# Two self attentions and eight experts of a decoder: scores by key issued earlier, dense keys copied later, bias sums added one expert earlier

## What was changed

In both self attentions the first scores by key (0, 0) are issued ahead of the transposes of the second pair's maxima, and the scores by query of four heads q = 1 change their order. In s0 the second half of the keys is transposed into the upper half of bank 7, behind a wait for the copies of the values out of that bank, and ACT copies its 64 dense rows behind the first pair's maxima, where it did so ahead of them. In the experts, the gates of both token tiles lie in 64 columns, so that one transpose and one product replace two and two; the bias sums are added behind expert 4, where it was expert 5.

```diff
-        b2 = sb("b2", [128, D])
+        b2 = sb("b2", [64, T * D])
-        gate = sb("gate", [128, T, D])
-        gateT = sb("gateT", [128, S])
+        gate = sb("gate", [128, T, 32])
+        gateT = sb("gateT", [64, 128])
...
+        def key_bank(L, half):
+
+            b, at = SELF_K[L][half]
+            return bankb(b)[:, at:at + SELF[L]["KG"] // 2 * S]
...
-        SELF_K, SELF_Q = {"s0": (6, 4), "s1": (4, 1)}, (3, 5, 6)
+        SELF_K, SELF_Q = {"s0": ((6, 0), (7, 512)), "s1": ((4, 0), (1, 0))}, (3, 5, 6)
...
                     act.wait_ge(kT_filled.sem, kT_filled.at(L, 2))
-                    act.copy(kdense[64:128, :], bankb(SELF_K[L][1])[64:128, 0:2 * S]).then_inc(kdense_late, 1)
...
                 pair_with_maxima(0)
+                if L == "s0":
+                    act.copy(kdense[64:128, :], key_bank(L, 1)[64:128, :]).then_inc(kdense_late, 1)
                 probabilities(0, 0, 1)
...
-                    act.copy(gateT[:, :], bank(6)[:, 0:S]).then_inc(gateT_ready, 1)
+                    act.copy(gateT[:, :], bank(6)[0:64, 0:128]).then_inc(gateT_ready, 1)
...
-                if e == 5:
+                if e == 4:
 
                     dve.wait_ge(b2_filled, 1)
                     dve.wait_ge(h_used, T * (e + 1))
...
                 for half in range(2):
+                    if half and L == "s0":
+                        pe.wait_ge(v_ready.sem, v_ready.at(L, 2 * T))
                     for g in range(KG // 2):
...
                 scores_by_query(0, 1, (1,))
                 pe.wait_ge(v_ready.sem, v_ready.at(L, 2 * T))
+                if L == "s0":
+                    pe.wait_ge(kdense_ready, 1)
                 pair_with_maxima(0)
+                scores_by_query(1, 1, (0,))
                 scores_by_query(1, 0, (1,))
-                scores_by_query(1, 1, (0,))
+                scores_by_key(0, 0)
+                scores_by_query(1, 1, (1,))
                 copied(BY_KEY)
                 if L == "s0":
-                    pe.wait_ge(kdense_ready, 1)
                     pe.wait_ge(kdense_late, 1)
                 pair_with_maxima(1)
-                scores_by_key(0, 0)
                 scores_by_key(0, 1)
-                scores_by_query(1, 1, (1,))
                 copied(REST)
                 if L == "s0":
                     pe.wait_ge(kz_spread, 4)
...
-                    for t in range(T):
-                        ins = pe.transpose(bank(6)[:, t * 128:t * 128 + 128], gate[:, t, :], col("ident"))
-                    ins.then_inc(gateT_filled, 1)
+                    pe.transpose(bank(6)[0:64, 0:128], flat(gate), col("ident")).then_inc(gateT_filled, 1)
                 if e == 3:
                     pe.wait_ge(gateT_ready, 1)
-                    for t in range(T):
-                        ins = pe.matmul(bank(7)[:, t * D:t * D + D], gateT[:, t * 128:t * 128 + 128], b2[:, :], start=True, stop=True)
-                    ins.then_inc(b2_filled, 1)
+                    pe.matmul(bank(7)[:, 0:T * D], gateT[:, :], b2[:, :], start=True, stop=True).then_inc(b2_filled, 1)
...
-    b2 = np.zeros((128, D), f32)
-    b2[:E] = g["L0_ffn_b2"]
+    b2 = np.zeros((64, T * D), f32)
+    b2[:E, :D] = b2[32:32 + E, D:] = g["L0_ffn_b2"]
```

More of the change, by code:

```diff
@@ L344, in key_block @@
             view = kz[L][W * a:W * a + W, :, :].rearrange("p (g a) s -> p g a s", a=HB)
-            src = bankb(SELF_K[L][half])[W * a:W * a + W, 0:KG // 2 * S].rearrange("p (g s) -> p g s", s=S)
+            src = key_bank(L, half)[W * a:W * a + W, :].rearrange("p (g s) -> p g s", s=S)
             return view[:, groups, a, :], src
@@ L1032, in attention @@
                     dve.wait_ge(kT_filled.sem, kT_filled.at(L, 2))
-                    dve.tensor_copy(kdense[0:64, :], bankb(SELF_K[L][1])[0:64, 0:2 * S]).then_inc(kdense_ready, 1)
+                    dve.tensor_copy(kdense[0:64, :], key_bank(L, 1)[0:64, :]).then_inc(kdense_ready, 1)
                 def queries_with_their_maxima(q):
@@ L1404, in attention @@
                             h = t * kv + (KG // 2 * half + g) * HB
-                            ins = pe.transpose(bankb(SELF_K[L][half])[:, g * S + t * 128:g * S + t * 128 + 128], ks[L][:, h:h + HB, :], identb[:, :])
+                            ins = pe.transpose(key_bank(L, half)[:, g * S + t * 128:g * S + t * 128 + 128], ks[L][:, h:h + HB, :], identb[:, :])
                     ins.then_inc(kT_filled.sem, 1)
```

## The program it belongs to

```python
# "s0": attention with 16 heads of 4 features, ahead of the experts
scores = einsum('bhsk,bhtk->bhst', Q[..., :4], K) / 2
ao = einsum('bhst,bhtv->bhsv', softmax(scores), V)
mla_out = concat([ao, zeros], -1) @ o_w + o_b
# 8 experts, the best 2 of each token
probs = softmax(mla_out @ router_w + router_b)
topw, topi = top_k(probs, 2); topw = topw / (topw.sum(-1) + 1e-8)
combine = sum(one_hot(topi, 8) * topw[..., None], axis=-2)
h1 = gelu(einsum('bsd,edf->ebsf', mla_out, w1) + b1)
h2 = einsum('ebsf,efd->ebsd', h1, w2) + b2
x = x + hs + 0.3 * einsum('bse,ebsd->bsd', combine, h2)   # hs = layernorm(x)
# "s1": attention with 16 query heads on 4 key heads of 8 features
qkt = einsum('brkqa,bkca->brkqc', q5, k) / sqrt(128)
s = einsum('brkqc,bkca->brkqa', softmax(qkt), v)
x = x + s + s @ w_o
```

## Where the time went without the edit

| what | value |
|---|---|
| time, two runs | 113.78 and 115.6 us (median 114.69) |
| the profiled execution's own time | 113.73 us |
| its span, slowest core | 111.9 us (cores 111.4 to 111.9) |
| PE busy | 98.4 us (88%) |
| DVE, ACT, POOL busy | 69.2, 62.7, 40.2 us |
| chain that ended last, by engine | PE 68%, DVE 16%, ACT 8%, issue 4% |
| L1425, scores by query | 32 products, mean 381 ns |
| L1463, scores by key | 64 products, mean 274 ns |
| L717, exponentials | 32, mean 602 ns |
| L1049, maxima of four heads | 12, mean 1224 ns |
| L1043, maxima of a pair | 8, mean 690 ns |

### Profiler output for the unedited kernel

The page is one execution under the profiler, slowest core; times in us unless marked ns, Lnnn a source line. Parts: engine busy times, 40 slices in busy tenths (PEclk is TensorE's granted clock), DMA queues, the critical chain, the costliest instruction groups (busy, mean ns, idle before and its releaser), DMA issues.

```text
span 111.9 us, 2234 instructions; the slowest of 8 cores (111.4 to 111.9 us)
## 1 busy us (share of the span) xinstructions
PE 98.4 (88%) x807; PEld 61.0 (55%) x807; DVE 69.2 (62%) x217; ACT 62.7 (56%) x154; POOL 40.2 (36%) x81
## 2 busy tenths in 40 slices
PE   5997998888769999999999989578999889989991
PEld 2574862445433244478999975414445357445591
DVE  0788477746699994244394286789962646846411
ACT  4146164443477977964654863886879132393170
POOL 7899489999326800003733005000000014000600
PEclk9999999999999999999999999999999999999999
DMA  3999999800000000000000000000000000000001
GB/s 85 147 233 200 192 364 354 309 22 0 0 9 0 0 0 0 6 0 0 0 0 0 6 0 3 0 0 0 0 6 0 0 0 0 6 0 0 0 0 47
DMA packets 2314, 5.56 MB, mean 50 GB/s; under 512 B 384, under 2 KB 1152, under 8 KB 2048
## 3 DMA queue, kind: packets, MB, share of 16 engines
q1 hardware_dynamic: 2160, 5.42, 17.8%
q10 hardware_dynamic: 144, 0.01, 0.1%
HBM read 5.30 MB, written 0.13 MB: 49 GB/s over the span
## 4 chain that ended last, share of the span: by engine, by line
PE 68%; DVE 16%; ACT 8%; issue 4%; POOL 2%; DVEq 0%; ACTq 0%; POOLq 0%
PE psum L1476 8%; PE psum L1463 7%; PE psum L1157 7%; PE psum L1585 6%; PE psum L1597 6%; PE psum L1425 4%; DVE qs_s L1043 2%; ACT P L645 2%; POOL rstd L458 2%; PE psum L1289 2%; PE psum L1635 2%; PE psum L1300 2%; PE psum L1649 2%; PE psum L1485 1%; DVE x L822 1%
## 5 line engine op out<-in xcount | busy, mean ns | idle before, releaser
L458 POOL TENSOR_TENSOR rstd<-veps,minus_half 128x1 f32<-128x1 f32 x10 | 5.4, 553 | 41.5 <-DVE veps L806 41.5
L717 ACT ACTIVATE P<-psum 128x512 f32<-128x512 f32 x32 | 17.6, 602 | 4.2 <-PE psum L1463 3.8
L1157 PE MATMUL psum<-busy 128*128 128x512 bf16 (+1 forms) x58 | 15.3, 369 | 1.3 <-POOL busy L486 1.3
L1049 DVE TENSOR_REDUCE qs_s<-psum 128x4 bf16<-128x1024 f32 x12 | 14.3, 1224 | 0.2 <-PE psum L1425 0.2
L1425 PE MATMUL psum<-kz_s,QA_s 128*128 128x512 bf16 x32 | 9.9, 381 | 1.7 <-ACT kz_s L664 0.5
L1463 PE MATMUL psum<-QM_s,kz_s 128*128 128x256 bf16 (+1 forms) x64 | 10.7, 274 | 0.3 <-ACT P L717 0.2
L1476 PE MATMUL psum<-P,vp_s 128*32 128x256 f32 x128 | 9.4, 388 | 0.0
L1157 PEld LDWEIGHTS psum<-busy 128*128 128x128 bf16 x58 | 6.2, 113 | 5.8 <-issue 2.3
L754 ACT ACTIVATE hid<-psum,later 128x256 f32<-128x256 f32 x16 | 6.7, 472 | 4.4 <-PE psum L1585 4.4
L1463 PEld LDWEIGHTS psum<-QM_s,kz_s 128*128 128x128 bf16 (+1 forms) x64 | 4.9, 97 | 6.7 <-DVE QM_s L1036 1.6
L1597 PE MATMUL psum<-w,hid 128*128 128x128 f32 x64 | 8.3, 276 | 0.0
(11 more groups left out here) (281 smaller groups left out, 203.5 us busy)
## 6 DMA issues: line engine op xcount, KB each, us to landing
w<-expert_w SPq DMA_DIRECT2D x2, 1024.0 KB, 14.0
fw<-mlp_w SPq DMA_DIRECT2D x2, 256.0 KB, 12.5
later<-weights_later SPq DMA_DIRECT2D x1, 487.0 KB, 12.7
mid<-weights_mid SPq DMA_DIRECT2D x1, 457.0 KB, 6.1
later_rows<-bias_rows_later SPq DMA_DIRECT2D x1, 456.0 KB, 12.0
late<-weights_late SPq DMA_DIRECT2D x1, 385.5 KB, 9.2
rows<-bias_rows SPq DMA_DIRECT2D x1, 256.0 KB, 7.3
early<-weights_early SPq DMA_DIRECT2D x1, 192.0 KB, 2.6
```

The source lines that it names most:

```text
L458: pool.tensor_tensor(rstd[:, kind, t:t + 1], veps[:, t:t + 1], minus_half[:, 0, 0:1], ALU.pow).then_inc(rstd_ready.sem, 1)
L717: act.activation(P[:, h:h + 2, kc, :], bank(at).rearrange("p (h s) -> p h s", h=2), ACT.Exp, scale=A["scale"]).then_inc(p_ready.sem, 1)
L1049: dve.tensor_reduce(qs[L][:, h:h + QH, 0], psum[:, 2 * t:2 * t + 2, :].rearrange("p b (h c) -> p (b h) c", c=S), AX.X, ALU.max, negate=Tru ...
L1157: pe.matmul(bank(to)[:, 0:width], busy[:, 0:128], busy[:, 0:width], start=True, stop=True)
```

## Expected

PE was taken to end the chain of waits in most places; minus 0.35 plus 0.15 minus 0.08, about minus 0.3 us, took 113.8 to 113.5 us, raised to a 113.8 median for the 115.6 run; range 112.9 to 114.9.

## On the chip

The kernel needs nearly the same time, 0.27% more.

The changed kernel took 114.15 us in the median of 30 runs, the kernel before 113.89 us in 29. The ratio is 1.0027, with a 95% interval of 1.0021 to 1.0033: slower by 0.3 us, where 0.3 us less had been forecast.

What follows compares the result with a forecast made beforehand.

Steps and rivals of the forecast that it cites:

- forecast -0.35: Experts: one gate transpose less and bias sums added earlier together give 0.35 us, the bias product unchanged.
- the bias product still streams 256 columns of f32, so its 0.45 us stay: Experts, on PE: merging the two bias products into one leaves their 0.45 us unchanged.
- The two other terms in the experts: Experts: one gate transpose less, 0.11 us, and bias sums added one expert earlier, some 0.24 us.
- One transpose less: Experts, on PE: one transpose of the gates goes, half of 0.22 us, so 0.11 us.
- Adding the bias sums behind expert 4: Experts' end: DVE adds the sums in idle time, so expert 6 is no longer begun late; some 0.24 us go.
- the last four updates: Experts' end, on DVE: from expert 6 on, the last four updates run back to back for 1.32 us.
- POOL's spread of 1.28 us: First self attention: hanging on the moved dense copy, it begins near 36.0 instead of 35.11; PE's next scores by query wait.
- +0.15 us with room to +0.4: First self attention as a whole: a loss of 0.15 us, anywhere from minus 0.2 to plus 0.4.
- the first scores by key 0.4 us sooner: First self attention: ACT's 0.58 us dense copy moves behind the maxima, so these scores come some 0.4 us sooner.
- The wait for the value copies: First self attention: the second half of the keys waits for these copies, losing about 0.15 us before the query transposes.
- Second attention: Second self attention: DVE's maxima, unbroken for 5.91 us, pace it; the earlier scores by key give perhaps 0.08 us.

## Review

### Why the prediction was wrong

The forecast was 0.3 us less, given as 113.8 us (113.5 from the faster of two runs, raised because the other took 115.6). The kernel took 0.3 us more: 114.15 against 113.89 us, ratio 1.0027 (1.0021 to 1.0033). The time lay within the stated range, but the sign was wrong. The kernel got slower because two parts of the change cost more than the rest gave. Copying the dense keys later in the first attention cost 0.52 us, and a bias product over 64 rows among products over 128 cost 0.38; the rest gave back 0.60. The prediction had counted some loss for the first and none for the second. It missed by 0.38 us in the experts (forecast -0.35, measured +0.03) and by 0.19 in the first attention (+0.15, +0.34).

**Main cause of the miss: 64 rows in a train of 128.** The step that failed is "the bias product still streams 256 columns of f32, so its 0.45 us stay". Columns were the wrong measure. The gates of both token tiles were packed in 64 columns, so the bias product contracts over 64 rows of the array, between experts' products over 128. On the chain that ended last it took 0.63 us, and the expert behind it 1.09 instead of 0.89, since the first weight loads no longer ran under the product before them. With the product put back over 128 rows, as one product of 256 columns, the experts' stage (from their first product to the first scaled keys of the second attention) fell from 17.07 to 16.69 us; with 64 rows alone put into the kernel before, it rose from 17.04 to 17.43 us, and the time by a ratio of 1.0041 (1.0016 to 1.0065). So 0.38 us were lost at two switches of about 0.2 each. The Trainium skill states under "TensorEngine Tiling (Array Packing)", section "Key Properties", that "Changing tiling mode (not just tile) drains the TensorE". For the rows the traces agree, at 0.19 and 0.20 us. At one change of columns they don't: the transpose of the gates, a 128*64 tile between 128*128 ones, took 0.11 us on the chain, half of the 0.22 that two full ones took, and the expert behind it 0.89 as ever, so that switch cost nothing to be seen.

**The two other terms in the experts had the right size.** One transpose less gave 0.11 us (0.22 to 0.11 on the chain). Adding the bias sums behind expert 4 gave 0.23 us where 0.24 was forecast: alone in the kernel before, it took the stage from 17.04 to 16.81 us (ratio 0.9969, 0.9950 to 0.9988). That this size fits so well is in part luck. The prediction let the last four updates, two each for experts 6 and 7, run back to back for 1.32 us from the end of PE's products for expert 6. With the addition moved, DVE began them 0.35 us sooner, they took 1.44 us, and the last of them waited for PE's last product, which sets the gain. Together with the loss of 0.38 the two leave +0.04 (the stage shows +0.03), not -0.35.

**First attention: right mechanism, wrong size.** The prediction said that the copy of the dense keys, moved behind the first pair's maxima, starts POOL's spread of 1.28 us too late, and that PE's next scores by query wait for it; it put the stage (from the first key transposes to the experts' first product) at +0.15 us with room to +0.4. It was +0.34 (20.49 to 20.83 us): PE idled 0.73 us until POOL's spread ended. With that copy alone put ahead again, all else as changed, the stage took 20.31 us. So the late copy cost 0.52 us in the changed order, and the earlier scores by key, the new bank, its wait and the order together gave 0.18 back. The prediction gave these two only one sum, and its loss came out too small.

Two of its steps can be checked against the profiles, counted from the first key transposes. It expected the first scores by key 0.4 us sooner; they came 0.30 sooner (4.38 us instead of 4.68), and ACT's first exponentials only 0.15 (4.96 instead of 5.11), for the moved copy now ran just ahead of them. The load for PE's next scores by query came 0.76 us later (6.34 instead of 5.58), and the transposes of the next maxima behind them 0.34 later (7.50 instead of 7.16), the loss of the stage. The difference lay in a stretch where PE had waited for exponentials before and no longer did; the prediction didn't name that wait.

The wait for the value copies did show: the eight key transposes took 0.80 us instead of 0.62, and the query transposes began 0.11 us later, where 0.15 was forecast. It stood in all variants with the new bank, the 20.31 us too, so it didn't decide the sign.

**Second attention: right.** 0.08 us were forecast, and the stage went from 20.70 to 20.62 us. The five maxima that pace it took 5.83 us in a row, 5.91 before. On the chain the four scores by key behind the first of them took 0.44 us instead of 0.61, and PE then waited for DVE's maxima, so little of that was kept. No run took this part alone, and the forecast of 0.08 had no working behind it, so that it fits to the hundredth is luck.

In sum: +0.38 for the rows, +0.52 for the late copy, against -0.11, -0.23, -0.18 and -0.08, is +0.30 us. With the copy ahead and 128 rows again, the rest of the change took 113.23 us, a ratio of 0.9939 (0.9929 to 0.9949).

### What to carry to other kernels

Packing a small f32 operand into fewer rows saved nothing on PE here and cost 0.38 us, as its neighbours use all rows: compare the tile form of a product (64*128 or 128*128) with those beside it, and pad with zeros to keep it. When a copy moves behind another to let that one go first, follow what hangs on the moved one to its last reader, here ACT, then POOL, then PE, and ask of each wait that is to absorb the delay whether another part of the same change takes it away. A gain and a loss in one commit hide each other: marks common to all versions separate them at about 0.03 us, far under what the totals of a few runs resolve.

### What the runs showed of the hardware that was not expected

The switch between 128 and 64 rows cost 0.19 us into it and 0.20 us out of it in f32 products, in the same way for one product of 256 columns (0.63 us instead of 0.43) and for two of 128 (0.64 instead of 0.45). One switch from 128 to 64 columns of the array, at full rows, the f32 transpose of the gates, cost nothing: its load began at 59.63, ahead of the end of the product before it at 60.01 on the chain.

```profile
59.63 0.11 PEld L1622 LDWEIGHTS psum<-early,gate 128*64 128x64 f32 x1
59.85 0.27 PE L1622 MATMUL psum<-early,gate 128*64 128x128 f32 x1
59.85 0.97 PEld L1606 LDWEIGHTS psum<-w,hid 128*128 128x128 f32 x8
```

That isn't so for every change of columns. The products with the values use 128*32 tiles. In the changed kernel their first load began together with their first product (39.30), and so it was for the scores by key behind them, over 128*128 (load 39.87, product 39.88), with 0.42 and 0.41 us without a load before. Two scores by key took 0.32 us on the chain there, and 0.22 behind scores by query. The type changes there too, from bf16 to f32 and back, so how much is due to the columns is open.

```profile
39.30 0.16 PEld L1484 LDWEIGHTS psum<-P,vp_s 128*32 128x32 f32 x8 [0.42 <-ACT P L721]
...
39.87 0.11 PEld L1471 LDWEIGHTS psum<-QM_s,kz_s 128*128 128x128 bf16 x2 [0.41 <-ACT QM_s L736]
```

The scores by key of the first attention (s0) use 64 rows too, in bf16. Four of them behind two scores by query took 0.54 us on the chain in the changed kernel, with load and product begun together (38.11, 38.12). The same four in the second (s1), over 128 rows, took 0.44, with the load begun 0.21 us ahead of the product at 77.75:

```profile
38.11 0.33 PEld L1471 LDWEIGHTS psum<-QM_s,kz_s 64*128 64x128 bf16 x4 [0.42 <-issue]
...
77.54 0.53 PEld L1471 LDWEIGHTS psum<-QM_s,kz_s 128*128 128x128 bf16 x4
```

That fits a cost of 0.10 us for this switch, but no run changed these rows alone. The last three fences are of the changed kernel's timeline.
